# First stage of a hybrid transformer block: projections one sequence at a time through four banks, factor groups between them, loads in another order, and roots by logarithm and exponential

## The edit

- Projections: one sequence per turn through four banks in rotation (`proj_bank`), with the transposed tokens of the next sequence produced ahead in a bank of their own.
- Factor groups: transposes and products are placed behind the projections of each sequence by the table `FACTORS`; one accumulation bank serves `w1` and then `w2`.
- Loads: the logits and two quarters of `fc1_B` are issued before the small weights; `fc1_B` is complete after the second store, `fc2_B` follows the third, the quarters of `fc2_A` follow the fourth to the seventh.
- Roots: layer norms and the RMS norm use Ln and Exp (scale -0.5) on ScalarE from one table set; VectorE's root steps and the reciprocals of the standard deviations go; the lags of normalisation and what follows it shrink by one slot. At the end of the attention stage the log/exp set is loaded between two gelus.

```diff
-L_DEN, L_DIFF, L_SQ, L_MS, L_NORM, L_OPT, L_OPROJ, L_STAT = 16, 17, 19, 19, 22, 22, 23, 23
+L_DEN, L_DIFF, L_SQ, L_MS, L_ROOT, L_NORM, L_OPT, L_OPROJ, L_STAT = 16, 17, 19, 19, 20, 21, 21, 22, 22
...
+        def load_log_exp(act):
+            nc.scalar.preload_act_table_set("natural_log_exp_and_others")
...
+        X_BANK, PROJ_BANK, FT_BANK, ACC_BANK = 0, 1, 5, 7
+        FACTORS = (((0, 1), ()), ((2,), (0,)), ((3,), (1,)), ((), (2,)), ((4, 5), (3,)), ((6, 7, 8), (4, 5, 6)),
+                   ((9, 10, 11), (7, 8, 9)), ((12, 13), (10, 11)), (range(14, FGROUPS), range(12, FGROUPS)))
+        def proj_bank(b, i):
+            return ps[:, PROJ_BANK + (3 * b + i) % 4, :]
...
             def _(sp):
...
                 sp.dma_start(a1, fc1_A.rearrange("k d r -> d k r")).then_inc(fc1_a_in, 16)
+                for i, w in enumerate((fc1_logits, fc2_logits)):
+                    sp.dma_start(logits[:, i, :], w.partition_broadcast(P)).then_inc(logits_in, 16)
+                load_fc1_b(0)
+                load_fc1_b(1)
                 for i, w in enumerate((bWq, bWk, bWv, bWo)):
                     sp.dma_start(wb_raw[:, i, :], w).then_inc(small_in, 16)
...
-                load_fc1_b(0)
                 for b in range(SEQS):
...
-                    if b < 3:
-                        load_fc1_b(1 + b)
-                    if b == 4:
+                    if b < 2:
+                        load_fc1_b(2 + b)
+                    if b == 2:
                         sp.dma_start(b2, ...).then_inc(fc2_b_in, 16)
-                    if b == 5:
-                        load_fc2_a(0)
-                for quarter in range(1, 4):
-                    load_fc2_a(quarter)
+                    if 3 <= b < 7:
+                        load_fc2_a(b - 3)
...
             def _(act):                       # first stage
-                load_table(act, ACT.Sqrt)
+                load_log_exp(act)
...
-                    nc.scalar.activation(std[:, c], moments[:, c, 1], ACT.Sqrt, bias=eps[:, 0:1]).then_inc(std_done, 1)
-                load_table(act, ACT.Exp)
+                    nc.scalar.activation(log_var[:, c], moments[:, c, 1], ACT.Ln, bias=eps[:, 0:1]).then_inc(log_done, 1)
+                    act.wait_ge(log_done, i + 1)
+                    nc.scalar.activation(rstd[:, c], log_var[:, c], ACT.Exp, scale=-0.5).then_inc(rstd_done, 1)
+                columns(0)
+                for b in range(SEQS):
+                    if b + 1 < SEQS:
+                        columns(b + 1)
+                    if b >= 2:
+                        act.wait_ge(parts_out[b % 2], 48 * (b // 2))
+                    for side in range(2):
+                        act.wait_ge(proj_done, 3 * b + side + 1)
+                        nc.scalar.copy(part_of(b % 2, side, 0), halves(proj_bank(b, side))).then_inc(high_done, 1)
...
+                    scale_factors(b)
...
             def _(dve):                       # first stage
+                for b in range(SEQS):
+                    split(b)
+                    if b + 2 < SEQS:
+                        rows(b + 2)
+                    if b == 0:
+                        mixing_weights()
+                        dve.wait_ge(s_mix, 5)
+                    if b == 1:
+                        lambdas()
+                    if b == 3:
+                        output_weights()
+                    scale_factors(b)
+                    if b == 4:
+                        dve.wait_ge(acc_done, 4)
+                        nc.vector.tensor_copy(w1[:], ps[:, ACC_BANK, :]).then_inc(w12_done, 1)
+                scale_factors(SEQS)
...
             def _(pe):                        # first stage
+                def factors(slot):
+                    ahead, behind = (list(x) for x in FACTORS[slot])
+                    for n in range(max(len(ahead), len(behind))):
+                        if n < len(behind):
+                            factor_products(behind[n])
+                        if n < len(ahead):
+                            factor_transposes(ahead[n])
+                transposes(0)
+                for b in range(SEQS):
+                    pe.wait_ge(xnT_done, b + 1)
+                    if b + 1 < SEQS:
+                        transposes(b + 1)
+                    for side in range(2):
+                        bank_free(b, side)    # waits for the reader of the bank's last contents
+                        for c in range(2):
+                            last = nc.tensor.matmul(proj_bank(b, side)[:, c * SEQ:(c + 1) * SEQ], ...)
+                        last.then_inc(proj_done, 1)
...
+                    factors(b)
...
+                factors(SEQS)
...
                     nc.scalar.activation(o_n.rearrange("p t h d -> p (t h d)"),
-                                         o1.rearrange("p t h d -> p (t h d)"), ACT.Square).then_inc(sq_done, 1)
+                                         o1.rearrange("p t h d -> p (t h d)"), ACT.Square,
+                                         scale=ROOT_OF_INV_DV).then_inc(sq_done, 1)
+            def inverse_root(it, j):
+                b = seq(it, j, L_ROOT)
+                if (j - L_ROOT) % UPS == 0 and live(b, SEQS):
+                    act.wait_ge(ms_raw, FIRST + b + 1)
+                    nc.scalar.activation(msum, msum, ACT.Ln, bias=eps[:, 0:1]).then_inc(ms_log, 1)
+                    act.wait_ge(ms_log, b + 1)
+                    if past(b):
+                        act.wait_ge(normed, FIRST + b)
+                    nc.scalar.activation(mrms, msum, ACT.Exp, scale=-0.5).then_inc(root, 1)
...
-                    nc.vector.tensor_scalar(msum, msum, 1.0 / DV, RMS_EPS, op0=ALU.mult,
-                                            op1=ALU.add).then_inc(ms_done, 1)
-            def root_step(it, j, point):
...
                     if slot == TAIL + 1:
                         feed_gelu_scalar(act, F1, 0)
+                        load_log_exp(act)
                     if slot == TAIL_OUT:
+                        load_table(act, ACT.Gelu_apprx_tanh)
```

More of the change, by code:

```diff
@@ L31 @@
 DV = 2 * DH
+ROOT_OF_INV_DV = 0.25
 MAPS = 2 * HEADS
@@ L337, in _ @@
                 load_fc1_b(0)
+                load_fc1_b(1)
+                for i, w in enumerate((bWq, bWk, bWv, bWo)):
+                    sp.dma_start(wb_raw[:, i, :], w).then_inc(small_in, 16)
+                sp.dma_start(wo_raw[:, :, :], Wo.rearrange("(c p) n -> p c n", p=P)).then_inc(small_in, 16)
+                for i, w in enumerate((lq1, lk1, lq2, lk2)):
+                    sp.dma_start(lam_in[:, i, :],
+                                 w.rearrange("h d -> (h d)").partition_broadcast(P)).then_inc(small_in, 16)
+                for i in range(P // DV):
+                    sp.dma_start(rms_col[DV * i:DV * (i + 1), :],
+                                 rms_scale.rearrange("(p a) -> p a", a=1)).then_inc(rms_in, 16)
                 for b in range(SEQS):
@@ L383, in _ @@
                     fill_stacks(pool, slot, consts, 6 + 3 * slot)
[L384 to L391, removed]
+                for b in range(SEQS):
+                    for side in range(2):
+                        pool.wait_ge(mid_done, 2 * b + side + 1)
+                        nc.gpsimd.tensor_tensor(part_of(b % 2, side, 2), halves(qk_rest[:, b % 2, side, :]),
+                                                part_of(b % 2, side, 1), op=ALU.subtract).then_inc(low_done, 1)
             @block.scalar
@@ L429, in _ @@
[L429 to L438, removed]
@@ new lines, in _, with scale_factors @@
+                    act.wait_ge(log_done, i + 1)
+                    nc.scalar.activation(rstd[:, c], log_var[:, c], ACT.Exp, scale=-0.5).then_inc(rstd_done, 1)
+                def scale_factors(slot):
+                    for i in FACTORS[slot][0]:
+                        if i >= 5 and i % 2 == 1:
+                            act.wait_ge(fT_ps, i + 1)
+                            if i >= 8:
+                                act.wait_ge(acc_done, i - 3)
+                            nc.scalar.activation(a2T[:, (i - 4) % 4, :], ps[:, FT_BANK + i % 2, :], ACT.Copy,
+                                                 scale=mix_col[:, 1, i - 4:i - 3]).then_inc(fT_done_act, 1)
@@ new lines, in columns @@
+                def columns(b):
+                    act.wait_ge(xT_done, b + 1)
+                    nc.scalar.copy(xnT1[:, b % 2, :], ps[:, X_BANK, 0:SEQ]).then_inc(xnT_done, 1)
+                columns(0)
[7 more added lines that the diff above has]
+                        nc.scalar.copy(part_of(b % 2, side, 0), halves(proj_bank(b, side))).then_inc(high_done, 1)
+                    act.wait_ge(proj_done, 3 * b + 3)
+                    for t in range(TPS):
+                        last = nc.scalar.copy(values[:, TPS * b + t, :, 0:DV],
+                                              proj_bank(b, 2)[:, t * 256:(t + 1) * 256]
+                                              .rearrange("p (h d) -> p h d", h=HEADS))
+                    last.then_inc(v_done, 1)
```

(131 more changed lines are left out.)

256 lines of the change are left out of this document (77 added, 179 removed).

## The computation

```python
x = X
x = x + attn_a(layernorm(x))   # differential attention, 16 heads, two causal softmax maps each, RMS norm
x = x + ffn(layernorm(x))
x = x + attn_b(layernorm(x))   # linear attention
x = x + ffn(layernorm(x))

# attn_a
Q, K, V = (X @ W).reshape(B, N, H, 16) for W in (Wq, Wk, Wv)
A1, A2 = causal(Q1 @ K1.T / sqrt(8)), causal(Q2 @ K2.T / sqrt(8))
O = (softmax(A1) - lam * softmax(A2)) @ V
O = O / sqrt(mean(O * O, -1) + 1e-5) * rms_scale * 0.2
return O @ Wo

# ffn: fc1_A (32, 128, 64), fc1_B (32, 64, 512), fc2_A (32, 512, 64), fc2_B (32, 64, 128)
W1 = sum_k softmax(fc1_logits)[k] * fc1_A[k] @ fc1_B[k]
W2 = sum_k softmax(fc2_logits)[k] * fc2_A[k] @ fc2_B[k]
return gelu(x @ W1) @ W2
```

## Where the time went without the edit

| what | value |
|---|---|
| time, median of 3 runs | 477.03 us (476.18 to 477.57) |
| the profiled execution: its time | 479.59 us |
| the profiled execution: its span | 477.4 us |
| busy TensorE, VectorE, ScalarE, GpSimd | 414.0, 316.5, 261.0, 222.2 us |
| DMA traffic | 34.48 MB, mean 72 GB/s |

### Its profile

How to read it: one execution, slowest core, us unless ns; L and a number is a source line. 1 busy time by engine, 2 the same in 40 slices (tenths; PEclk the granted TensorE clock), 3 DMA queues, 4 the chain that set the end, 5 groups by cost and what they waited for, 6 DMA issues and landing times.

```text
span 477.4 us, 10025 instructions
## 1 busy us (share of the span) xinstructions
PE 414.0 (87%) x3380; PEld 267.7 (56%) x3380; DVE 316.5 (66%) x1139; ACT 261.0 (55%) x608; POOL 222.2 (47%) x332
## 2 busy tenths in 40 slices
PE   1666879978999989998998999896989899999996
PEld 0554635964655555555555555543567666655674
DVE  6575331249888979889897988934144499999311
ACT  2523310211677767676675767778757753354742
POOL 9433310035545647475454747556300577865100
PEclk9988779995899999999999999999899999999999
DMA  8589999907445455544145540000000000000011
GB/s 211 144 252 319 270 268 224 121 2 100 61 56 69 60 67 71 69 62 62 30 56 68 69 69 3 3 3 2 0 2 0 1 0 3 0 1 1 0 45 44
DMA packets 45041, 34.48 MB, mean 72 GB/s; under 512 B 19264, under 2 KB 40896, under 8 KB 43456
## 3 DMA queue, kind: packets, MB, share of 16 engines
q1 hardware_dynamic: 44992, 33.86, 37.4%
HBM read 25.20 MB, written 8.39 MB: 70 GB/s over the span
## 4 chain that ended last, share of the span: by engine, by line
PE 44%; DVE 11%; ACT 9%; issue 8%; POOL 4%; DMA 1%; DVEq 0%; SPq 0%; POOLq 0%; ACTq 0%
PE ps L1005 7%; PE ps L1049 6%; PE ps L1222 5%; PE ps L1026 5%; PE ps L1053 4%; DVE arena L1356 3%; PE ps L1030 2%; PE ps L1008 2%; PE ps L1213 2%; DVE arena L1369 2%; PE ps L1000 2%; PE ps L1126 2%; PE ps L1425 2%; PE ps L1096 2%; ACT arena L806 2%
## 5 line engine op out<-in xcount | busy, mean ns | idle before, releaser
L806 ACT ACTIVATE arena<-ps 128x512 f32<-128x512 f32 x192 | 115.0, 607 | 57.2 <-PE ps L1026 34.7
L758 POOL TENSOR_SCALAR_AFFINE_SELECT arena<-arena 128x256 f32<-128x256 f32 (+1 forms) x192 | 91.2, 485 | 92.8 <-ACT arena L806 91.0
L953 DVE TENSOR_REDUCE arena<-ps 128x2 f32<-128x512 f32 x128 | 85.9, 683 | 8.4 <-PE ps L1008 8.2
L948 DVE CUSTOM_DVE_ANT_0 ps<-ps,future 128x128 f32<-128x128 f32 x256 | 66.4, 320 | 10.8 <-PE ps L1000 9.1
L1297 POOL TENSOR_TENSOR arena<-arena 128x1024 f32<-128x1024 f32 x16 | 34.2, 2137 | 27.8 <-DVE arena L1382 27.3
L1049 PE MATMUL ps<-arena 128*17 128x256 f32 x512 | 40.1, 385 | 0.0
L1008 PE MATMUL ps<-future_bf,ident_bf 128*128 128x256 bf16 x128 | 37.0, 289 | 0.0
L1425 PE MATMUL ps<-arena,upto 128*128 128x384 f32 x96 | 36.0, 487 | 0.3 <-DVE arena L1356 0.3
L948 DVE DVE_READ_ACCUMULATOR2_ANT arena<- 128x1 f32 x256 | 35.6, 139 | 0.0
L388 POOL TENSOR_TENSOR qk_parts_sb<-qk_rest,qk_parts_sb 128x512 bf16<-128x512 f32 x16 | 19.1, 1211 | 30.6 <-DVE qk_parts_sb L492 30.6
L1222 PE MATMUL ps<-w,arena 128*128 128x128 f32 x256 | 30.3, 276 | 1.7 <-ACT arena L1189 1.2
(11 more groups left out here) (148 smaller groups left out, 836.8 us busy)
## 6 DMA issues: line engine op xcount, KB each, us to landing
qk_parts<-qk_parts_sb SPq DMA_DIRECT2D x16, 384.0 KB, 4.2
stack<-qk_parts SPq DMA_DIRECT2D x24, 256.0 KB, 6.8
arena<-qk_parts SPq DMA_DIRECT2D x24, 256.0 KB, 6.8
arena<-in_L_ffn_fc_B_dram SPq DMA_DIRECT2D x4, 1024.0 KB, 7.5
arena<-in_L_ffn_fc_A_dram SPq DMA_DIRECT2D x16, 256.0 KB, 5.0
xs<-in_L_attn_a_X_dram SPq DMA_DIRECT2D x4, 256.0 KB, 4.0
qk_parts<-qk_parts_sb SPq DMA_DIRECT2D x8, 128.0 KB, 4.7
out_dram<-xs SPq DMA_DIRECT2D x4, 256.0 KB, 2.3
```

The costliest lines, as they stand in the source:

```text
L758: nc.gpsimd.affine_select(out=diag, in_=diag, compare_op=ALU.is_ge, fill=0.0, base=0, pattern=[[0, 2 if s < 2 else UMAPS], [1, P]], channe ...
L806: nc.scalar.activation(probs[:, r, s, :], ps[:, bank, :], ACT.Exp, scale=SCALE).then_inc(exp_done, 1)
L948: last = nc.vector.tensor_tensor_reduce(out=block, in0=block, in1=future[:], scale=1.0, scalar=LOWEST, op0=ALU.add, op1=ALU.max, accum_out ...
L953: last = nc.vector.tensor_reduce(out=rowmax[:, gs, 1, at:at + 2], in_=ps[:, bank, :].rearrange("p (m k) -> p m k", m=2), axis=AX, op=ALU.max)
```

## Measured

The kernel now needs 1.3% less time.

The changed kernel takes 471.19 us (470.19 to 472.45, 4 runs), against 476.77 us (476.18 to 477.57) for the kernel before: ratio 0.987, 95% interval 0.985 to 0.990. The prediction was 459 us with a range of 452 to 469; the change gained 5.6 us where 18 were forecast.

A forecast was written before the change was run, and what follows sets the result against it. The prediction took loads to end the first stage and TensorE to limit the attention. It summed 477.0 - 13.5 (first stage) - 3.5 (attention) - 1.0 (its end) = 459 us, range 452 to 469.

The forecast's parts named there:

- All three terms of the sum: First stage 13.5 us gained, root's steps leaving VectorE in the attention 3.5 us, end of the attention 1 us net.
- The factor groups leave the path: First stage: twelve groups go into projection gaps; six transposes and eight products remain behind the last projection, about 11 us.
- First score matmul at about 90 us: End of the first stage: loads end it, so the attention starts at about 90 us instead of 103.64, 13.5 us gained.
- the first stack load and the last four groups at about 88: End of the first stage: after the last fc2_A quarter at 77 to 80 us, both were expected at about 88 us.
- TensorE's order: First stage, slow side: late fc2_A quarters hold back projections, 8 us each for four, total about 478 us; chance of slower 0.04.
- The stretches ahead of the attention cannot shrink by more, as the same bytes move: Before the attention: no gain beyond the forecast 13.5 us, because the loads and stores move the same bytes.
- 3.5 us from VectorE's relief in the attention: Attention: about 26 us of root steps leave VectorE; TensorE is the limit, and 3.5 of its 19 us idle are gained.
- 1 us net at the end of the attention: End of the attention: one slot less and fewer reciprocals on VectorE gain 1 us net of added table loads.
- added table loads: End of the attention: ScalarE's extra table loads, a cost already netted within the 1 us gain.

## Looking back

### Why the prediction was wrong

The main cause of the measured 5.6 us: the factor groups moved into the gaps of the projections and brought the start of the attention from 103.6 to 94.0 us, and the root on ScalarE gave 4.1 us of that back at the end of the attention. The new place of the groups and the new order of the loads, on which it rests, were not run apart. The prediction said faster, which was right, but the gain was a third of the 18 us forecast. All three terms of the sum missed. In the profiles the first stage gave 9.6 us for 13.5, the steady part of the attention 1.5 for 3.5, and its end lost 4.1 us where 1 was to be gained; this last one is the largest miss, 5.1 of 11 us. Term by term:

- **The factor groups leave the path: right.** It was forecast that the last four groups end about 88 us; TensorE's last product ended at 87.6 us. The last `fc2_A` quarter, forecast for 77 to 80 us, had landed at 81.0.
- **First score matmul at about 90 us: wrong by 4 us.** The step that failed is "the first stack load and the last four groups at about 88". The stack (the queries and keys that the score matmuls read back from DRAM) is read only after the last store has landed: its reads were issued from 83.5 us, and the three of the first stack had landed at 93.9 us. Without this wait TensorE would have started some 2 us behind its last product, as it did before the change, so the read cost 4.4 us. Before the change the same reads were issued from 80.5 us and hidden behind TensorE's factor products up to 101.7 us; the change removed their cover. The prediction gave them no term of their own.
- **TensorE's order.** The prediction named, as the way to the slow side, that a late `fc2_A` quarter holds back the next projection, and priced it at 8 us for each of four quarters. It happened once, at the first quarter: a wait of 5.1 us that opened 13.5 us between two stores. With these groups, and those behind them, placed one sequence later and nothing else changed, the kernel took 465.7 us instead of 471.2 and the attention began at 86.7 us instead of 94.0; so one occurrence cost 7.4 us of the first stage, and the price was right. The mechanism should have been in the likeliest case with one occurrence: the quarter is issued behind the fourth store and first used behind the fifth sequence's projections. Its issue began at 45.0 us, TensorE was ready for it at 47.4 us, and it had landed at 52.5 us.
- **"The stretches ahead of the attention cannot shrink by more, as the same bytes move": wrong.** With the first `fc2_A` groups one sequence later they shrank by another 7 us, and no byte was saved; the last quarter had landed at 74.2 us and TensorE's last product ended at 80.8. So it is partly luck that the forecast start of the attention was only 4 us off: the loads could end earlier than forecast, and the late quarter and the read of the stack took it back. Bytes are not equal, though. With the read of the stacks moved in among the loads, at 121 GB/s on fully busy DMA engines, the kernel took 475.7 us, and a quarter of `fc2_A` took 10.7 us to issue instead of 4.0.
- **3.5 us from VectorE's relief in the attention: wrong.** The 26 us of work did leave VectorE. But with the root, its lags and its table set put back as before the first to last score group took 205.2 us against 205.3, so the work had not held TensorE up. The 1.5 us between 206.8 us before and 205.3 us after therefore do not come from the root. With the root on ScalarE and only the first stage's order of reads changed, or that and the order of the groups, this part took 206.5 and 206.0 us, so such differences appear without any edit to it; what makes them was not tested.
- **1 us net at the end of the attention: wrong in sign.** It lost 4.1 us. The step that failed is the netting of "added table loads" against shorter lags. ScalarE now loads the log/exp set after one gelu and the gelu set before the next. The second load with its first use puts 1.4 us between the last squares and the rows that TensorE waits for. The wait for the mean squares, the logarithm and the exponential put another 1.4 us. TensorE, idle for 4.34 us instead of 1.50, then ran at a granted clock of 0.50 and needed 5.6 us for what took 4.2. With the RMS root back on VectorE and no such loads the kernel took 465.7 us; with only the two loads added to that, 469.1 us. The prediction did not ask what stands between the last squares and TensorE's next input.

With the root on VectorE and the first `fc2_A` groups one sequence later the kernel took 459.9 us. That this is close to the forecast 459 is chance: its first stage gave 16.2 us in place of 13.5, and the root on ScalarE, which was to give 4.5, is not in it. The Trainium skill (ScalarE: Activation LUTs, What ACT_TABLE_LOAD costs) puts a switch of table sets at 1283 ns for the load and 1380 ns for a drain. The trace agrees on the load, 1.28 us; but between the instruction ahead of it and its start there are 0.02 us, so the drain does not show here and the measurement decides.

One thing stays open: the kernel with the root back on VectorE, unchanged in the first stage, began the attention 1.9 us earlier in its profile than the changed kernel (92.1 against 94.0 us). Of its 5.5 us, 4.2 are found at the end of the attention; where the other 1.3 come from is not shown.

### What to carry to other kernels

When work that ended a stage is taken away, list everything that it covered, here a read-back behind the last store, and give each a term with the landing time that the trace of before shows (there the first stack's reads landed 11.4 us behind their first issue). In a queue or an engine that works in program order, place the first user of a load a full turn behind its issue: one slot in a table was worth 5.5 us. A few microseconds of ScalarE ahead of TensorE's input at a stage's end cost more than themselves, while 26 us of VectorE inside a stage bound elsewhere cost nothing that these profiles show.

### What the runs showed of the hardware

- **TensorE's clock.** At the end of the attention, idle times of 1.49 and 1.50 us left the granted clock at 1.00, and 32 matmul instructions took 3.74 us. After 3.00 us idle they took 5.36 us, and after 4.34 us 4.65 us plus 0.46 us more for the transposes ahead of them, at a granted clock of 0.50, the lower of the two levels (1.2 GHz). The longer idle time did not cost more than the shorter. The Trainium skill (TensorE: Matmul & The Clock Gate, What's actually happening) says that the throttled state is the default and that activity releases it; the trace agrees, from 0.50 at 338.9 to 1.00 after 343 us.
- **The clock at the start of the attention.** It is at 0.50 for some 17 us in both kernels, though TensorE is busy for nine tenths of that time (14.24 of 16 us, 12.78 of 14 us). The first four score matmuls took 0.58 us in the changed kernel, at 0.50, and 0.40 us in the kernel before, where the clock was still at 1.00 and fell two microseconds later. The activity here did not bring the full clock back as soon as at the end of the attention. The first window is the kernel before, the second the changed one:

```profile
106.00:122.00 16.00, 14.24 (x76) 8.38 (x77) 14.81 (x67) 3.13 (x6) 8.69 (x8) 0.50 0.70 94
94.00:108.00 14.00, 12.78 (x68) 7.17 (x69) 13.12 (x61) 0.91 (x2) 5.34 (x4) 0.50 0.75 88
```

- **Reads of the stacks.** They moved 119 to 123 GB/s from 88 to 94 us of the changed kernel, with the DMA engines fully busy, while loads and stores of the first stage reached 309 GB/s. The page of the profile lists issues and landings, but only the windows' DMA share beside GB/s shows that such a read displaces other traffic.
- **Busy DMA engines show up on SyncE.** Four `fc2_A` issues took 4.0 us in the changed kernel and 10.7 us behind the read of the stacks.
